# Thirty-six transposes of the identity matrix added at the start of TensorE's program

## The chip, the cores and the metric

The kernel runs on one core of one Trainium2 chip. Its time is the device time of one execution in microseconds (us). A core has five engines with a queue of instructions each: TensorE (PE: matmuls and transposes, with PEld for its weight loads), VectorE (DVE), ScalarE (ACT), GpSimd (POOL) and SyncE (SP, which issues the DMAs here). An engine takes its instructions strictly in the order in which they are written, and semaphores hold it where it needs another's result.

TensorE's clock has two levels, 1.2 and 2.4 GHz. The profile has a column for the granted clock, in which 1.00 is the full level and 0.50 the half level.

## The reference, cut to what matters

One layer of a transformer over x, 2048 tokens of 256 features, all in float32: half of a feed-forward part, attention with 16 heads, half of the same feed-forward part again.

```python
def _L0_ffn_ref(x, gate_W_packed, gate_scales, up_W_packed, up_scales, down_W_packed, down_scales):
    # each weight is a 4-bit code, looked up in a table of 16 values, times the scale of its block of 32
    Wg = dequant_nvfp4(gate_W_packed, gate_scales)
    Wu = dequant_nvfp4(up_W_packed, up_scales)
    Wd = dequant_nvfp4(down_W_packed, down_scales)
    gate = jnp.einsum('th,nh->tn', xt, Wg)
    up = jnp.einsum('th,nh->tn', xt, Wu)
    gelu = jnp.tanh(0.7978845608028654 * (gate + 0.044715 * gate ** 3)) * gate * 0.5 + gate * 0.5
    out = jnp.einsum('tn,hn->th', gelu * up, Wd)
...
x = x + 0.5 * _L0_ffn_ref(_layernorm(x, axis=-1), ...)
x = x + _L0_attn_ref(_layernorm(x, axis=-1), ...)      # causal softmax attention, 16 heads of 16
x = x + 0.5 * _L0_ffn_ref(_layernorm(x, axis=-1), ...)
```

## The kernel before, in words

Tokens are worked on in four blocks of 512 (`NB = 4`), and each block as four tiles of 128. The hidden 2048 columns of the feed-forward part are 16 steps `q` (`NQ = 16`) of 128. The weights of the feed-forward part come as packed codes and are decoded in 12 jobs (`JOBS = 3 * NG`): one job is a quarter of the gate, the up or the down matrix. Everything is issued from Python loops that are written out in full, so an engine's order is the order in which its own function calls its helpers; nothing reorders it.

One decoding job `n` passes through three engines:

- ACT takes the low bytes of the codes (`take_byte`, L1177) and spreads the scales (`widen`, L1190 and L1194).
- PE turns the codes (`turn_codes`, L730, four bf16 transposes against `identb`) and the scales (`turn_scales`, L739, four float32 transposes against `ident`).
- ACT copies the turned codes out of PSUM (L1201). DVE decodes them (L1432 to L1437), and multiplies by the turned scales, which it reads from PSUM (L1445; L1453 for the first 128 columns of jobs 0 and 1).
- ACT rounds that to the high part of the weight (L1207, L1212), and DVE takes the difference as its low part (L1460, L1466).

At the start DVE also takes the layer norm of block 0 (L92, L1478, L1482, L1492, L1498, which writes `xb`), PE turns `xb` with eight float32 transposes (`turn(0)`, L123), ACT copies them out as the high part of `xt` (L1229), and DVE makes its low part (L1505). PE's first real matmuls, `gate_up` (L779: six matmuls of 512 columns for one half step), need `xt` and the weights of jobs 0 and 1. Behind them come ACT's gelu (L1235, preceded once by the load of its table), DVE's products (L1515, L1510), ACT's L1241, and PE's `down` (L794).

In DVE's program the order of the start is: norm of block 0, decode and first scale of job 0, the same of job 1, low part of `xt`, low parts of the first weights, then the rest of jobs 0 and 1 (`scale_weight`, `weight_low`), and then, step by step, one more job beside each step of block 0.

GpSimd makes `ident` (L653, L655) and its bf16 copy `identb` (L658); the semaphore `ident` counts these three. PE waits for 3 before anything else.

PSUM is one tensor of eight banks of 512 float32 columns. Bank 0 is first written by `gate_up(0, 0, 0)`; the transposes of jobs 0 and 1 use banks 1, 3, 4 and 5 (`decode_banks`), and `turn(0)` uses 6 and 7.

Later, from about 340 us on, the attention over pairs of tiles begins (scores L875, row maxima's products L903, weighting with the values L964, transposes of its output L976), beside the last projections (L826, L838), whose results go through DRAM before the late keys can be used.

Of the kernel before, what the change touches and what calls it, by code (L numbers as in the profile page):

```python
# [16 lines left out]
P = 128  # L17
# [35 lines left out]
def build_program(nc, h, Wq, bq, Wk, bk, Wv, bv, Wo, bo, gW, gS, uW, uS, dW, dS, out):  # L53
# [6 lines left out]
    with outer:  # L60
# [11 lines left out]
        ident = sb("ident", [P, P], F32)  # L72
# [7 lines left out]
        psum = outer.enter_context(nc.psum_tensor("psum", [P, 8, BT], F32))  # L80
# [38 lines left out]
        def turn_tensor(xb, bank):  # L119

            for pl in range(PL):
                for i in range(SUB):
                    last = nc.tensor.transpose(psum[:, bank + pl, i * P:(i + 1) * P],  # L123
                                               xb[:, i, pl::PL], ident[:, :])
            return last


        def program(s, t):
# [18 lines left out]
            def xt_bank(use):  # L147
                return {0: 6, Q_USE[NB - 1]: 0}.get(use, 4)
# [233 lines left out]
            with ExitStack() as st:  # L382
# [90 lines left out]
                with nc.Block() as block:  # L473
# [249 lines left out]
                    def _(pe):  # L723

                        def turn_codes(n):
                            pe.wait_ge(s["byte"], n + 1)
                            if n >= 2:
                                pe.wait_ge(s["turned"], n)
                            for i in range(GT):
                                last = nc.tensor.transpose(psum[:, decode_banks(n)[0], i * HALF:(i + 1) * HALF].bitcast(BF16),  # L730
                                                           byte[:, n % 2, i * P:(i + 1) * P], identb[:, :])
                            last.then_inc(s["turned_c"], 1)

                        def turn_scales(n):
                            pe.wait_ge(s["wide"], 2 * n + 2)
                            if n >= 2:
                                pe.wait_ge(s["weight"], n)
                            for i in range(GT):
                                last = nc.tensor.transpose(psum[:, decode_banks(n)[1], i * P:(i + 1) * P], wide[:, n % 2, i, :],  # L739
                                                           ident[:, :])  # L740
                            last.then_inc(s["turned_s"], 1)


                        def turn(use):
                            kind, b = NORMS[use]
                            pe.wait_ge(s["xb"], use + 1)
                            if use == 1:
                                pe.wait_ge(s["weight"], JOBS)
                                pe.wait_ge(s["turned"], JOBS)
                            elif kind == "F" and b >= 2:  # L750
                                pe.wait_ge(s["full"], NU * (b - 1))
                                pe.wait_ge(s["v"], SUB * (b - 1))
                            elif (kind, b) == ("Q", 0):
                                pe.wait_ge(s["wfull"], 3)
                            elif kind == "Q" and b < NB - 1:
                                pe.wait_ge(s["max_read"], sum(n for (e, q), n in EARLY_SLOTS.items() if (e, q) < (b + 1, 5)))
                                pe.wait_ge(s["x_free"], sum(1 for e, q in EARLY_TURNS if (e, q) < (b + 1, 5)))
                            elif (kind, b) == ("Q", 3):
                                pe.wait_ge(s["product"], LAST)
                            if use:  # L760
                                pe.wait_ge(s["xt_lo"], use)
                            turn_tensor(xb, xt_bank(use)).then_inc(s["xt_turned"], 1)

                        def gate_up(b, q, m):
                            k = b * NQ + q
                            if k >= 2:
                                pe.wait_ge(s["product"], k - 1)
                            elif k == 1:
                                pe.wait_ge(s["weight"], 2)
                                pe.wait_ge(s["turned"], 2)  # L770
                            g, o = q // GT, (q % GT) * P
                            if k == 0:
                                pe.wait_ge(s["first_w_lo"], m + 1)
                            elif b == 0 and (q == 1 or q % GT == 0):
                                pe.wait_ge(s["w_lo"], 3 * g + m + 1)
                            n = 0
                            for pl in range(PL):
                                for a, c in PASSES:
                                    last = nc.tensor.matmul(psum[:, 2 * m + q % 2, :],  # L779
                                                            w_part[a][:, 3 * g + m, pl, o:o + P], xt[:, b % 2, c, pl, :],  # L780
                                                            start=(n == 0), stop=(n == 5))
                                    n += 1
                            last.then_inc(s["gu"], 1)
# [59 lines left out]
                        def project(b, part):  # L843

                            unit(NU * b + part)
                            if part < 2:
                                rows_of_v(SUB * b + 2 * part)
                                rows_of_v(SUB * b + 2 * part + 1)
# [83 lines left out]
                        def early_step(b, q, u):  # L932

                            if u < 2 or u in early_at[2, 13][0] or u in early_at[3, 11][0]:
                                done = 1 if u < 2 else 2 if b == 2 else 3
                                pe.wait_ge(s["full"], NU * done)
                                pe.wait_ge(s["v"], SUB * done)
                                if done == 2:
                                    pe.wait_ge(s["xt_lo"], F_USE[NB - 1] + 1)
                            slot_step(early, u)  # L940
# [100 lines left out]
                        def down2(b, q):  # L1041
# [9 lines left out]
                            for i in range(SUB):  # L1051
# [6 lines left out]
                                if i % 2 == 1:  # L1058
                                    last.then_inc(t["down"], 1)

                        pe.wait_ge(s["ident"], 3)
                        for n in range(2):
                            turn_codes(n)
                            turn_scales(n)
                        turn(0)
                        for b in range(NB):
                            pe.wait_ge(s["xt_lo"], F_USE[b] + 1)
                            for q in range(NQ):
                                n = JOB_OF.get(q) if b == 0 else None
                                if n is not None:  # L1070
                                    turn_codes(n)
                                for u in early_at[b, q][0]:
                                    early_step(b, q, u)
                                gate_up(b, q, 0)
                                if n is not None:
                                    turn_scales(n)
                                for u in early_at[b, q][1]:
                                    early_step(b, q, u)
                                gate_up(b, q, 1)
                                if b == 0 and q == 14:  # L1080
                                    turn(F_USE[1])
                                if b == 1 and q == 0:
                                    turn_weight(0)
                                    turn_weight(1)
                                if b == 1 and q == 2:
                                    turn_weight(2)
                                if b and q == 5:
                                    turn(Q_USE[b - 1])
                                if b and 7 <= q <= 10:
                                    project(b - 1, q - 7)  # L1090
                                if 0 < b < NB - 1 and q == 11:
                                    turn(F_USE[b + 1])
                                for u in early_at[b, q][2]:
                                    early_step(b, q, u)
                                if q >= 2:
                                    down(b, q - 2)
                                elif b:
                                    down(b - 1, NQ - 2 + q)
# [771 lines left out]
```

## Time and profile before

| | |
|---|---|
| median of 3 runs | 1051.04 us (1050.92 to 1051.94) |
| the profiled execution | 1051.94 us |
| its span, first to last instruction | 1050.2 us |
| mean granted clock of TensorE | 0.997 |
| busy: PE / DVE / ACT / POOL | 1010.4 / 696.6 / 553.4 / 98.4 us |
| instructions: PE / DVE / ACT / POOL | 9514 / 1605 / 1008 / 337 |
| chain of waits, share of the span | PE 83%, DVE 8%, ACT 4%, issue 2%, DMA 2% |

The span is 1.7 us shorter than the profiled execution's own time; that remainder lies outside the recorded instructions. The profiled execution is the longest of the three. TensorE is busy for 96% of the span, and its least busy slices are the first (6 tenths) and a few of 9 tenths. The chain of waits is followed back from the last instruction; an engine that is not in it over some stretch costs nothing there by being idle.

A busy time is the sum of the recorded durations with overlaps counted once; a row's duration is that of the instruction from its start to its modelled end, and neighbouring matmuls overlap, so the distance from start to start is shorter than the duration.

### The profile page before, as it was taken

The page shows a single profiled execution, that of the slowest core. Times are in us where ns is not written, and L with a number is a line of the kernel's source. Part 1 is how long each engine was busy: PE and PEld are TensorE (multiplying, and loading weights), DVE is VectorE, ACT ScalarE, POOL GpSimd, SP SyncE. Part 2 cuts the span into 40 slices and gives each one's busy share as a digit, 9 for nine tenths or more (in the row PEclk, how much of TensorE's full clock was granted, in tenths as well). Part 3 has the DMA queues.
Part 4 walks back from the last instruction along what each step waited for, and adds up shares of the span by engine and source line. Part 5 has one row for each costly group of instructions (what it writes and reads, how often), then busy time and mean ns, then how long its engine had stood idle before and what let it go on. Part 6 is the DMA issues. An engine that isn't in the chain of part 4 may idle for free.

```text
span 1050.2 us, 23390 instructions
## 1 busy us (share of the span) xinstructions
PE 1010.4 (96%) x9514; PEld 698.5 (67%) x9514; DVE 696.6 (66%) x1605; ACT 553.4 (53%) x1008; POOL 98.4 (9%) x337
## 2 busy tenths in 40 slices
PE   6999999999999899989999999999999989999998
PEld 4888888887887444348877774444444434588887
DVE  7986545657647678755778877889889851443333
ACT  6754442442343667753322226787887877633332
POOL 0000000000000336320000000121021111100000
PEclk9999999999999989999999999999999999999999
DMA  7000043043031363121000002121210100000000
GB/s 208 2 20 17 2 138 74 1 139 74 1 81 61 86 165 94 52 58 36 1 1 21 1 1 63 34 46 38 57 38 3 22 3 1 2 1 1 21 1 21
DMA packets 85283, 44.20 MB, mean 42 GB/s; under 512 B 48056, under 2 KB 85176, under 8 KB 85176
## 3 DMA queue, kind: packets, MB, share of 16 engines
q1 hardware_dynamic: 85176, 42.71, 15.7%
q8 instruction: 75, 1.23, 0.5%
q14 instruction: 32, 0.26, 0.1%
HBM read 25.63 MB, written 16.78 MB: 40 GB/s over the span
## 4 chain that ended last, share of the span: by engine, by line
PE 83%; DVE 8%; ACT 4%; issue 2%; DMA 2%; SPq 0%; POOL 0%; ACTq 0%; DVEq 0%; POOLq 0%
PE psum L1034 17%; PE psum L779 15%; PE psum L875 10%; PE psum L964 9%; PE psum L1053 8%; PE psum L794 8%; PE psum L903 7%; PE psum L899 3%; DVE attn_part_max L1571 3%; ACT attn_prob L1362 2%; PE psum L826 1%; PE psum L123 1%; PE psum L1009 1%; DMA qk_rows<-qkv_parts 1%; PE psum L976 1%
## 5 line engine op out<-in xcount | busy, mean ns | idle before, releaser
L1357 ACT ACTIVATE attn_prob<-psum 128x512 f32<-128x512 f32 (+3 forms) x508 | 236.6, 543 | 71.2 <-PE psum L875 69.2
L1571 DVE TENSOR_REDUCE attn_part_max<-psum 128x1 f32<-128x512 f32 x384 | 241.8, 684 | 31.7 <-PE psum L899 16.5
L779 PE MATMUL psum<-ffn_xt,all_w_hi 128*128 128x512 f32 x512 | 166.8, 407 | 0.0
L964 PE MATMUL psum<-attn_prob,attn_vals 128*32 128x512 f32 (+3 forms) x1280 | 146.0, 531 | 4.1 <-POOL attn_prob L693 3.6
L1574 DVE CUSTOM_DVE_ANT_0 attn_junk<-psum,attn_mask 128x128 bf16<-128x128 f32 (+3 forms) x256 | 116.1, 489 | 42.5 <-PE psum L903 25.8
L1398 ACT ACTIVATE ffn_act_out<-psum 128x512 f32<-128x512 f32 x64 | 38.3, 599 | 142.7 <-PE psum L1034 142.0
L1053 PE MATMUL psum<-all_w_hi,ffn_inner 128*128 128x256 f32 x512 | 103.3, 287 | 0.2
L779 PEld LDWEIGHTS psum<-ffn_xt,all_w_hi 128*128 128x128 f32 x512 | 92.3, 191 | 16.6
L779 PE MATMUL psum<-ffn_xt,all_w_lo 128*128 128x512 f32 x256 | 101.5, 396 | 0.0
L794 PE MATMUL psum<-all_w_hi,ffn_inner 128*128 128x256 f32 x512 | 100.7, 282 | 0.3 <-DVE all_x L1522 0.2
L693 POOL TENSOR_SCALAR_AFFINE_SELECT attn_prob<-attn_prob 128x128 f32<-128x128 f32 x256 | 72.7, 299 | 264.2 <-ACT attn_prob L1357 203.2
L1235 ACT ACTIVATE ffn_act_out<-psum 128x512 f32<-128x512 f32 x64 | 38.2, 597 | 96.8 <-PE psum L779 96.4
L1510 DVE TENSOR_TENSOR ffn_inner<-ffn_act_out,ffn_inner 128x512 fp32r<-128x512 f32 x64 | 44.1, 690 | 65.4 <-ACT ffn_inner L1241 65.1
L1034 PE MATMUL psum<-ffn_xt_odd,all_w_hi 128*128 128x512 f32 x256 | 85.2, 414 | 0.0
L794 PEld LDWEIGHTS psum<-all_w_hi,ffn_inner 128*128 128x128 f32 x512 | 82.6, 189 | 3.4 <-issue 1.1
L1053 PEld LDWEIGHTS psum<-all_w_hi,ffn_inner 128*128 128x128 f32 x512 | 82.9, 189 | 2.1 <-DVE ffn_inner L1673 0.6
L1034 PE MATMUL psum<-ffn_xt_even,all_w_hi 128*128 128x512 f32 x256 | 83.5, 407 | 0.2 <-DVE ffn_xt_even L1668 0.2
L1678 DVE TENSOR_TENSOR ffn_act_out<-ffn_act_out,psum 128x512 f32<-128x512 f32 x64 | 43.8, 685 | 58.9 <-ACT ffn_act_out L1398 58.5
L1404 ACT ACTIVATE ffn_inner<-ffn_act_out 128x512 fp32r<-128x512 f32 x64 | 40.4, 631 | 63.5 <-PE psum L1053 53.4
L1053 PE MATMUL psum<-all_w_lo,ffn_inner 128*128 128x256 f32 x256 | 71.4, 279 | 0.0
L794 PE MATMUL psum<-all_w_lo,ffn_inner 128*128 128x256 f32 x256 | 71.3, 278 | 0.0
L1362 ACT ACTIVATE attn_prob<-psum 128x1024 f32<-128x1024 f32 (+3 forms) x66 | 53.6, 868 | 22.3 <-PE psum L875 21.9
(166 smaller groups left out, 1640.5 us busy)
## 6 DMA issues: line engine op xcount, KB each, us to landing
qk_rows<-qkv_parts SPq DMA_DIRECT2D x16, 384.0 KB, 2.6
qk_rows<-qkv_parts SPq DMA_DIRECT2D x16, 256.0 KB, 3.0
attn_q_early<-qk_rows SPq DMA_DIRECT2D x8, 384.0 KB, 4.0
attn_k_early<-qk_rows SPq DMA_DIRECT2D x8, 384.0 KB, 4.0
attn_vals<-v_rows SPq DMA_DIRECT2D x48, 64.0 KB, 3.7
attn_q_more<-qk_rows SPq DMA_DIRECT2D x8, 384.0 KB, 3.5
attn_k_more<-qk_rows SPq DMA_DIRECT2D x7, 384.0 KB, 4.6
attn_k_late<-qk_rows SPq DMA_DIRECT2D x6, 384.0 KB, 3.6
```

The costliest lines, as they stand in the source:

```text
L693: nc.gpsimd.affine_select(out=tile, in_=tile, compare_op=ALU.is_ge, fill=0.0, base=0, pattern=[[1, P]], channel_multiplier=-1).then_inc(s[ ...
L779: last = nc.tensor.matmul(psum[:, 2 * m + q % 2, :], w_part[a][:, 3 * g + m, pl, o:o + P], xt[:, b % 2, c, pl, :], start=(n == 0), stop=(n ...
L794: last = nc.tensor.matmul(psum[:, ACC + i // 2, (i % 2) * H:(i % 2 + 1) * H], inner[:, a, q % 2, i * P:(i + 1) * P], w_part[e][:, 3 * (c / ...
L875: last = nc.tensor.matmul(psum[r:r + 32, score_bank(n), at:BT], keys(key_load(g, c))[part, j, o * P + r:o * P + r + 32], queries(g)[part, ...
L903: last = nc.tensor.matmul(psum[k:k + 32, max_bank(n), 0:cols], queries(g)[0:KR, hd, i * P + k:i * P + k + 32], keys(r)[0:KR, hd, 0:cols], ...
L964: last = nc.tensor.matmul(psum[32 * hd:32 * hd + 32, O0, at:BT], vals[:, key_slot(r) * SUB + kb % SUB, VALUES_AT[hd]:VALUES_AT[hd] + 32], ...
L1034: last = nc.tensor.matmul(psum[:, 2 * m + q % 2, :], w_part[a][:, 3 * g + m, pl, o:o + P], xt2[b % 2][:, c, pl, :], start=(n == 0), stop=( ...
L1053: last = nc.tensor.matmul(psum[:, ACC + i // 2, (i % 2) * H:(i % 2 + 1) * H], inner2[:, a, q % 2, i * P:(i + 1) * P], w_part[e][:, 3 * (c ...
L1357: nc.scalar.activation(prob[:, n % PRING, at:BT], psum[:, score_bank(n), at:BT], ACT.Exp).then_inc(s["exp"], 1)
L1362: nc.scalar.activation(prob[:, n % PRING:n % PRING + 2, at:BT], psum[:, bank:bank + 2, at:BT], ACT.Exp).then_inc(s["exp"], 2)
L1571: nc.vector.tensor_reduce(to, psum[:, bank, :], AX.X, ALU.max).then_inc(s["max_read"], 1)
L1574: nc.vector.tensor_tensor_reduce(out=junk[:, hd % 2, 0:cols], in0=psum[:, bank, 0:cols], in1=mask[:, BT - cols:BT], scale=1.0, scalar=STAR ...
```

## The change

One helper and two calls of it in TensorE's program. `keep_awake(count)` issues `count` float32 transposes, each with the identity matrix as both operands, into the first 128 columns of PSUM bank 0. No instruction reads these columns before `gate_up(0, 0, 0)` overwrites them, and the new transposes signal no semaphore.

```diff
+                        def keep_awake(count):
+
+                            for _ in range(count):
+                                nc.tensor.transpose(psum[:, 0, 0:P], ident[:, :], ident[:, :])
+
                         pe.wait_ge(s["ident"], 3)
+                        keep_awake(22)
                         for n in range(2):
                             turn_codes(n)
                             turn_scales(n)
                         turn(0)
+                        keep_awake(14)
                         for b in range(NB):
                             pe.wait_ge(s["xt_lo"], F_USE[b] + 1)
```

TensorE's program at its start, before the change: the transposes of the codes and the scales of jobs 0 and 1, the eight of `turn(0)`, the codes of job 2, and the first matmuls.

```order
L730 MATMUL psum<-all_identb,decode_byte 128x128 x4
L739 MATMUL psum<-all_ident,attn_q_early 128x128 x4
L730 MATMUL psum<-all_identb,decode_byte 128x128 x4
L739 MATMUL psum<-all_ident,attn_q_early 128x128 x4
L123 MATMUL psum<-all_ident,ffn_xb 128x128 x8
L730 MATMUL psum<-all_identb,decode_byte 128x128 x4
L779 MATMUL psum<-ffn_xt,all_w_hi 128x512 x2
```

The same place in the changed kernel (there the new transposes are at line 1064).

```order
L1064 MATMUL psum<-all_ident 128x128 x22
L730 MATMUL psum<-all_identb,decode_byte 128x128 x4
L739 MATMUL psum<-all_ident,attn_q_early 128x128 x4
L730 MATMUL psum<-all_identb,decode_byte 128x128 x4
L739 MATMUL psum<-all_ident,attn_q_early 128x128 x4
L123 MATMUL psum<-all_ident,ffn_xb 128x128 x8
L1064 MATMUL psum<-all_ident 128x128 x14
L730 MATMUL psum<-all_identb,decode_byte 128x128 x4
L779 MATMUL psum<-ffn_xt,all_w_hi 128x512 x2
```

Twenty-two instructions stand ahead of everything that TensorE did, and fourteen between the transposes of block 0 and those of job 2; the order of the rest, on TensorE and on the other engines, is what it was. (Behind line 1061 each line number of the changed kernel is higher by 7.)

## Rows read from the trace of the kernel before

**Rows 1.** Chain of waits in order of time: start, us, what holds the chain.

```profile
1.89 4.50 DMA decode_early_codes<-in_L_ffn_gate_W_packed
6.42 0.64 ACT decode_byte L1177
7.19 0.60 PE psum L730 x4
...
10.62 1.72 PE psum L123 x8
...
12.36 1.03 ACT ffn_xt L1229
...
13.41 0.42 DVE ffn_xt L1505
...
25.57 1.14 DVE decode_weight L1445
...
26.85 0.30 PE psum L739
```

**Rows 2.** Busy time in three stretches: from:to length, PE, PEld, DVE, ACT, POOL.

```profile
5.44:27.22 21.78, 16.59 (x78) 12.91 (x79) 21.02 (x50) 16.04 (x28) 0.00 (x0) 1.00 0.75 211
7.95:13.40 5.45, 4.12 (x20) 3.15 (x18) 5.22 (x16) 3.55 (x7) 0.00 (x0) 1.00 1.13 326
13.40:26.80 13.40, 11.35 (x50) 8.69 (x50) 13.24 (x23) 10.65 (x19) 0.00 (x0) 1.00 0.53 160
```

**Rows 3.** Timeline of the start: start, us, instruction, [idle before and what ended it].

```profile
1.59 0.29 POOL L658 CAST all_identb<-all_ident 128x128 bf16<-128x128 f32 x1
```

**Rows 4.** Timeline of PE, the start.

```profile
10.41 1.91 PE L123 MATMUL psum<-all_ident,ffn_xb 128*128 128x128 f32 x8
14.70 0.61 PE L730 MATMUL psum<-all_identb,decode_byte 128*128 128x128 bf16 x4 [2.38 <-DVE ffn_xt L1505]
...
19.90 0.70 PE L779 MATMUL psum<-ffn_xt,all_w_hi 128*128 128x512 f32 x2
20.44 0.40 PE L779 MATMUL psum<-ffn_xt,all_w_lo 128*128 128x512 f32 x1
```

**Rows 5.** Timeline of ACT and DVE, the start.

```profile
11.36 0.42 ACT L1212 ACTIVATE all_w_hi<-decode_weight 128x256 fp32r<-128x256 f32 x1 [1.13 <-DVE decode_weight L1453]
...
12.89 0.42 DVE L1453 SCALAR_TENSOR_TENSOR decode_weight<-attn_q_early,psum 128x256 f32<-128x256 f16 x1
...
17.82 0.58 ACT L1201 ACTIVATE decode_turned<-psum 128x512 uint16<-128x512 bf16 x1
...
19.45 1.28 ACT L1235 ACT_TABLE_LOAD   x1
20.87 0.60 ACT L1235 ACTIVATE ffn_act_out<-psum 128x512 f32<-128x512 f32 x1
...
21.62 0.68 DVE L1515 TENSOR_TENSOR ffn_act_out<-ffn_act_out,psum 128x512 f32<-128x512 f32 x1
```

**Rows 6.** Durations in ns, min/median/max: L123 at the start and in all; L779 at the start and from 21 us.

```profile
L123 PE MATMUL psum<-all_ident,ffn_xb x8: 421/421/421, 10.4 to 11.9; 128*128 128x128 f32 x8
...
L123 PE MATMUL psum<-all_ident,ffn_xb x96: 270/283/421, 10.4 to 951.1; 128*128 128x128 f32 x96
...
L779 PE MATMUL psum<-ffn_xt,all_w_lo x3: 628/628/628, 16.1 to 19.5; 128*128 128x512 f32 x3
...
L779 PE MATMUL psum<-ffn_xt,all_w_lo x34: 388/394/398, 21.4 to 59.6; 128*128 128x512 f32 x34
```

**Rows 7.** Timeline of PE around 346 us.

```profile
346.58 1.22 PE L123 MATMUL psum<-all_ident,ffn_xb 128*128 128x128 f32 x8 [1.60 <-DVE ffn_xb L1498]
```

**Rows 8.** PE's longest wait behind 30 us.

```profile
368.42 0.62 PE L903 MATMUL psum<-attn_k_early,attn_q_more 96*32 96x512 bf16 x4 [2.90 <-DVE attn_part_max L1571]
```

**Rows 9.** PE in stretches: from:to length, busy, granted clock, DMA share, GB/s.

```profile
365.50:368.40 2.90, 0.02 (x4) 0.97 0.45 132
368.40:375.00 6.60, 6.58 (x72) 0.50 1.17 256
```

**Rows 10.** What PE waited for from 8 to 27.4 us: total, times, longest.

```profile
PE psum L739 <- DVE decode_weight L1445: 0.8, 1, 0.8
```

## The prediction

> **What bounds the kernel now.** I read the page's first part for the whole: TensorE is busy for 96% of the span and holds 83% of the chain, so something that makes TensorE faster where it is the bound would count in full. The change touches only its first 13 us, so the second view is the chain of waits in order of time, from zero to where TensorE takes it over for good. [Rows 1] show it: the codes' DMA until 1.89 + 4.50 = 6.39, ACT's byte copy, then PE from 7.19 (codes and scales of two jobs, then the eight transposes of block 0) until 10.62 + 1.72 = 12.34, ACT's copy of `xt`, and from 13.41 DVE, with one short turn of ACT, until 25.57 + 1.14 = 26.71. Only at 26.85 does PE come back into the chain, released by the DVE multiplication L1445. Before that PE had stood idle for 0.8 us for the same reason [rows 10].
>
> The third view is the busy time in stretches, since a chain names one engine even where two are tied. From the arrival of x at 5.44 until 27.22 DVE is busy 21.02 of 21.78 us; in 7.95 to 13.40, where the chain names PE and ACT, it is busy 5.22 of 5.45; and in 13.40 to 26.80, 13.24 of 13.40 [rows 2]. DVE is the bound of the whole start, and PE only looks like one in its first half. In steps: DVE ends its second L1453 at 12.89 + 0.42 = 13.31 [rows 5], and starts L1505 at 13.41, when ACT's copy of `xt` has ended. So the PE route is late by 0.10 us, and no more.
>
> **The clock at the start.** The granted clock reads 1.00 from the first microsecond, but the durations do not agree with that column here. A `gate_up` matmul of 512 columns takes 628 ns between 16.1 and 19.5 us, and 394 ns from 21.4 us on; a transpose of `turn(0)` takes 421 ns at 10.4 us [rows 6], and eight of the same take 1.22 us in all at 346.58 [rows 7], against 1.91 at 10.41 [rows 4]. I read these as the lower level (1.2 GHz) until about 19.9 us and the higher one (2.4 GHz) after it: the pair at 19.90 takes 0.70 us for two [rows 4]. The change is therefore aimed at something that is there: about 5.1 us of transposes and 5.2 us of first matmuls run at the half level.
>
> **The change part by part.**
>
> *The 22 ahead of the first codes.* They start when `identb` is made: 1.59 + 0.29 = 1.88 [rows 3], so near 1.93. The pace of such transposes at the lower level is (1.91 - 0.42) / 7 = 0.213 us from start to start [rows 4, 6]. The last starts at 1.93 + 21 x 0.213 = 6.40, and the queue is free at 1.93 + 22 x 0.213 = 6.62. The first codes can be turned at 7.19 [rows 1], so the cover is 7.19 - 6.62 = 0.57 us: ACT's wait for the codes' DMA hides all 22. Without that cover they would cost 4.7 us. The bound on the bad side is that nothing overlaps: 22 x 0.421 = 9.26, end at 11.19, and 4.0 us late. I take no cost, since seven intervals of the same shape ran at 0.213. Were the clock to rise among them, the cover grows.
>
> *What a higher clock gives before 13.4 us.* Suppose that it has risen by 7.19. The pace falls to (1.22 - 0.28) / 7 = 0.134 us (eight in 1.22 us, one lasting 0.283 in the median of all 96 [rows 6, 7]), so `turn(0)` shrinks from 1.91 to 1.22 us, and the four transposes of scales ahead of it shrink from 4 x 0.213 to 4 x 0.134, or 0.3 us. PE would finish `turn(0)` 0.7 + 0.3 = 1.0 us earlier, near 11.3. What is late next is ACT: its L1212 ends at 11.36 + 0.42 = 11.78 [rows 5], so the copy of `xt` starts at about 11.8 instead of 12.36 and ends 0.56 us earlier. But then DVE is late: it is busy until 13.31 and starts L1505 at 13.33 instead of 13.41. The gain that reaches the chain is 0.08 us. L1453 does not move: what it waits for was there, DVE having been busy without a break but 0.23 us in that stretch [rows 2].
>
> *What it gives from 13.4 to 26.85.* PE's matmuls would run at 394 instead of 628 ns, for 5.2 us. DVE was idle for 13.40 - 13.24 = 0.16 us in all [rows 2], and part of that is ACT's. PE merely waits longer than its 0.8 us [rows 10] before 26.85. Gain between 0 and 0.16, taken as 0. An earlier gelu is no way around this: its table is being loaded from 19.45 to 20.73 [rows 5], so it could start 0.14 us earlier at best, in front of a DVE that is full.
>
> *The 14 behind `turn(0)`.* They signal nothing and stand between `turn(0)` and the codes of job 2, which can start at 14.70 because DVE's L1505 frees them [rows 4]. At the higher level they take 14 x 0.134 = 1.9 us from about 11.2 and end near 13.1, inside the time in which PE is idle anyway (2.38 us, to 14.70). At the lower level they take 14 x 0.213 = 2.98 us from 10.41 + 8 x 0.213 = 12.11, and end at 15.10: the codes are 0.40 us late. Behind them are queued `gate_up` of step 0 and the scales of job 2. ACT takes the turned codes only at 17.82 [rows 5], so these do not matter. The `gate_up` pair does: before, its last matmul ended at 20.44 + 0.40 = 20.84 [rows 4], ACT's gelu began at 20.87, lasted 0.60 to 21.47, and DVE used it at 21.62 [rows 5]. With PE 0.40 us late, gelu ends at 21.87 and DVE starts at about 21.89 instead of 21.62, 0.27 us late with no slack behind it. So the cost is 0 with the clock up and 0.27 us with the clock low. Without any overlap 14 would take 14 x 0.421 = 5.9 us and end at 18.0, 3.3 us late; 0.13 of it is swallowed, which leaves 3.2. I take the first value, zero, since the forecast has the clock up; the pace of seven such intervals speaks against the last.
>
> *After 27 us* not one instruction differs, and the clock is at its higher level in either kernel (but for one stretch, in the rivals). The additions cost no DMA and no semaphore.
>
> **Sum.** Against the profiled execution: 1051.94 - 0.08 = 1051.86, of which the span is 1050.1. The profiled execution is 0.90 us above the median of its three runs, so the median to expect is 1051.04 - 0.08 = 1050.96, say **1051.0 us**. The best that the start could give is the idle time of DVE in both stretches, 0.23 + 0.16 = 0.4 us.
>
> **The rivals.**
>
> *The change does not do what it says: the clock stays low.* From 7.19 to 12.34 PE did little but transposes, 24 of them, and their duration at the end is still that of the lower level [rows 1, 6]; then 5.2 us from 14.70 with real matmuls in them were enough for the rise at 19.9 [rows 4]. So transposes may be the wrong work. Against that, the 5.1 us had short gaps in them and stood between two idle stretches, while now 4.7 us without a gap stand ahead of them. If the clock stays low, the first part gives 0, the 14 delay the first matmuls by 0.40 us, and 0.27 of it reaches the chain: 1051.04 + 0.27 = 1051.3. The Trainium skill has a rule that speaks for this rival: "TensorE: Matmul & The Clock Gate", Part 4 (PE-mode transpose), says that transposes are not counted as TensorE activity in the way matmuls are, so that the full clock doesn't engage for them. By that rule the time is the 1051.3 of this rival, by its opposite the 1051.0 of the forecast. This trace agrees as far as it goes, with 421 ns at the end of 5.1 us of transposes, but has no gapless run of them.
>
> *The first codes come late (the slow side).* The place is the 22, and the price is one to one: a late L730 passes through ACT's copy, the second codes, `turn(0)` and ACT's `xt` into DVE, which has no slack behind it. It decides from a pace of (7.19 - 1.93) / 22 = 0.239 us, only 12% above my 0.213, and a loss of more than 0.2% (2.1 us) needs 0.239 + 2.1 / 22 = 0.33 us. For it speaks that all 22 write the same PSUM columns and read one tile as both operands, which no row shows; against it, the eight of `turn(0)` write neighbours in one bank, with `ident` as one operand, and keep to 0.213. With no overlap at all it gives 1051.0 + 4.0 = 1055.0. At a pace of 0.25 it would be 0.2 us, not to be seen.
>
> *The clock falls elsewhere (the fast side).* Behind a wait of 2.90 us PE runs from 368.4 to 375.0 at a granted clock of 0.50 [rows 8, 9]: 6.6 us of work that takes 3.3 at the full clock, on a chain that is all PE's there. The wait of 1.60 us at 346.58 brought no fall [rows 7]. If the changed kernel escaped the fall, it would be near 1051.0 - 3.3 = 1047.7. The change moves nothing there but the time, by less than 0.1 us, and the three runs lie within 1.0 us of each other, so this fall hardly comes and goes.
>
> **How the numbers follow.** The measurement of this kernel can tell about 0.2%, or 2.1 us, from no change. The forecast (clock up early, hidden by DVE) has 0.48, the clock that stays low 0.43, the late codes 0.05 (a loss above 2.1 us in 0.03 of it), the other fall 0.04. The first two both mean no change and hold 0.91. With a spread of 1.0 us in three runs of the same kernel, a best case of -0.4 from DVE's idle time, and some lateness of the first codes or the 14, the range is 1049.9 to 1052.3. Faster by more than 0.2%: 0.04. Slower by more than 0.2%: 0.04. Within: 0.92.
>
> **What the profile after would show.** The 22 start near 1.93 and end before 7.19 (wrong: PE's first codes start later than 7.2, and DVE's L1505, now L1512, later than 13.4). If the clock rose, `turn(0)` takes 1.2 us for its eight and the first `gate_up` matmuls take about 394 ns; if it did not, 1.9 us and 628. In either case DVE's busy time between 5.4 and 27 us stays at 21.0 us, PE's idle time before the scales at about 26.8 grows from 0.8 us (clock up) or shrinks to about 0.7 (clock low: 0.27 later at its end, 0.40 at its beginning), and this take-over by PE moves from 26.85 to 26.8 or to 27.1. The forecast is wrong if the take-over moves by more than 0.5 us, which would mean that DVE was not the bound of the start, or if the time changes through the stretch at 368 us.

## The result, and the profile after

| | before | after |
|---|---|---|
| median of 17 runs each | 1051.34 us (1049.90 to 1052.71) | 1049.28 us (1048.29 to 1050.31) |
| ratio | | 0.9983, 95% interval 0.9977 to 0.9990 |
| the profiled execution, its span | 1051.94, 1050.2 us | 1049.06, 1047.3 us |

By the two medians the change makes the kernel 2.1 us faster (0.20%); the measured ratio puts it at 0.17%, or 1.8 us, and its interval does not reach 1. The forecast was 1051.0 us, with a range of 1049.9 to 1052.3: the measured median lies 0.6 us below its lower end. The gain is small but real, and it is not where the prediction looked.

The start first. TensorE's timeline of the changed kernel:

```profile
1.94 4.44 PE L1064 MATMUL psum<-all_ident 128*128 128x128 f32 x22 [1.94 <-POOL all_identb L658]
7.08 0.40 PE L730 MATMUL psum<-all_identb,decode_byte 128*128 128x128 bf16 x4 [0.69 <-ACT decode_byte L1184]
...
9.74 1.12 PE L123 MATMUL psum<-all_ident,ffn_xb 128*128 128x128 f32 x8
10.70 1.69 PE L1064 MATMUL psum<-all_ident 128*128 128x128 f32 x14
14.48 0.40 PE L730 MATMUL psum<-all_identb,decode_byte 128*128 128x128 bf16 x4 [2.09 <-DVE ffn_xt L1512]
14.80 0.74 PE L779 MATMUL psum<-ffn_xt,all_w_hi 128*128 128x512 f32 x2
...
16.15 0.63 PE L779 MATMUL psum<-ffn_xt,all_w_lo 128*128 128x512 f32 x1
...
26.63 0.63 PE L739 MATMUL psum<-all_ident,attn_q_early 128*128 128x128 f32 x4 [1.12 <-DVE decode_weight L1452]
```

The 22 end 0.7 us before the first codes. The clock is up when these come: four L730 take 0.40 us instead of 0.61, and eight L123 take 1.12 instead of 1.91 [rows 4]. It does not stay up. Behind the idle 2.09 us, and 1.5 us of work after them, it falls, as the stretch from 16 to 19 us shows (columns: from:to length, busy, granted clock, DMA share, GB/s):

```profile
16.00:19.00 3.00, 2.82 (x10) 0.50 1.10 348
20.00:27.00 7.00, 5.87 (x35) 1.00 0.01 4
```

None of that counts for much: TensorE (PE) takes over the chain at 26.63 us instead of 26.85 [rows 1], 0.22 us earlier, and it had waited 1.12 us for it instead of 0.8 [rows 10].

So 0.22 of the 2.9 us between the two spans come from the first 27 us. I set each of TensorE's 9514 old matmuls and transposes beside itself in the other trace, and took the difference of the two start times. It is -0.21 us at 30 us, -0.41 at 100 and -0.44 at 310, goes to -1.31 at 310.96 and to -1.79 at 316.18 (times of before), and then to -2.90 between 368 and 376 us, where it stays to the end. The 0.2 us between 30 and 310 us gather in steps of 0.04; two traces of unchanged code, set beside that of before in the same way, have 0.1 and 0.25 of them too (e1, and e4 up to there, below). Two places hold the rest, 1.35 and 1.1 us.

**The first place** is a write of q and k to DRAM. SyncE's issues in before, with the landing times of the DMAs issued in 300 to 307 us behind them:

```profile
301.32 2.75 SPq L502 DMA_DIRECT2D qk_rows<-qkv_parts  x3
304.12 1.13 SPq L506 DMA_DIRECT2D v_rows<-qkv_rows_v  x2
```

```profile
q8 instruction: 1, 0.02, 1.2%
...
qk_rows<-qkv_parts SPq DMA_DIRECT2D x1, 128.0 KB, 4.2
```

and in after:

```profile
300.88 1.55 SPq L502 DMA_DIRECT2D qk_rows<-qkv_parts  x3
302.47 1.42 SPq L506 DMA_DIRECT2D v_rows<-qkv_rows_v  x2
```

```profile
qk_rows<-qkv_parts SPq DMA_DIRECT2D x1, 128.0 KB, 2.9
```

The three issues take 2.75 us before and 1.55 after, and the third write lands 4.2 us after its issue instead of 2.9. The row "q8 instruction" says what else moved in before, and is absent after: one load of 16 KB of instructions. The single DMA records put it at 302.36 us in before, just when the third write is issued; in after the one that answers to it is at 296.40. Who waits for the landing is ACT, which may not overwrite the buffer earlier; in before, and in after:

```profile
306.58 0.63 ACT L1265 ACTIVATE qkv_parts<-qkv_full 128x512 bf16<-128x512 f32 x1 [2.49 <-DMA qk_rows<-qkv_parts]
```

```profile
304.78 0.63 ACT L1272 ACTIVATE qkv_parts<-qkv_full 128x512 bf16<-128x512 f32 x1 [1.14 <-DMA qk_rows<-qkv_parts]
```

ACT's next evacuation (L1258) is late by as much, and PE needs it. In before and in after:

```profile
310.96 0.39 PE L899 MATMUL psum<-attn_k_early,attn_q_more 96*128 96x512 bf16 x1 [0.70 <-ACT qkv_full L1258]
```

```profile
309.65 0.39 PE L899 MATMUL psum<-attn_k_early,attn_q_more 96*128 96x512 bf16 x1
```

A second wait follows in before and is gone in after; it makes the step at 316.18:

```profile
316.18 0.49 PE L899 MATMUL psum<-attn_k_more,attn_q_more 96*128 96x128 bf16 x2 [0.38 <-DVE attn_part_max L1574]
```

Every trace below that has the first wait has this one too (0.38 to 0.39 us), and no other has it. How DVE comes to be late there I have not followed.

**The second place** is the fall of the clock of [rows 8, 9]. It is there after, too, behind the same wait of 2.9 us, but the lower level is granted for 3.4 us by the clock's records and not for 6.8. Two stretches of after:

```profile
366.60:370.90 4.30, 4.27 (x52) 0.61 1.18 242
370.90:372.00 1.10, 1.10 (x36) 0.98 1.14 249
```

### The profile page after: what moved, and what is told of

It is laid out like the page before. It is cut to its first block, busy times and chain, and to the rows that moved or that the text cites. A ratio compares the mean times of both kernels' runs of the same rounds, so it can differ in the third digit from the quotient of the medians.

```text
span 1047.3 us, 23461 instructions
## 1 busy us (share of the span) xinstructions
PE 1012.5 (97%) x9550; PEld 701.3 (67%) x9550; DVE 696.3 (66%) x1605; ACT 553.2 (53%) x1008; POOL 98.4 (9%) x337
## 3 DMA queue, kind: packets, MB, share of 16 engines
q8 instruction: 75, 1.23, 0.5%
## 4 chain that ended last, share of the span: by engine, by line
PE 86%; DVE 8%; ACT 3%; issue 2%; DMA 1%; POOL 0%; SPq 0%; ACTq 0%; POOLq 0%; DVEq 0%
PE psum L1034 17%; PE psum L779 16%; PE psum L875 10%; PE psum L964 9%; PE psum L794 8%; PE psum L1053 8%; PE psum L903 7%; PE psum L899 3%; DVE attn_part_max L1578 3%; PE psum L826 2%; ACT attn_prob L1369 2%; PE psum L1009 1%; PE psum L838 1%; PE psum L123 1%; PE psum L976 1%
## 5 line engine op out<-in xcount | busy, mean ns | idle before, releaser
L779 PE MATMUL psum<-ffn_xt,all_w_hi 128*128 128x512 f32 x512 | 165.9, 405 | 0.0
L779 PEld LDWEIGHTS psum<-ffn_xt,all_w_hi 128*128 128x128 f32 x512 | 91.8, 190 | 16.7
L779 PE MATMUL psum<-ffn_xt,all_w_lo 128*128 128x512 f32 x256 | 101.3, 396 | 0.0
```

The costliest lines, as they stand in the source:

```text
L779: last = nc.tensor.matmul(psum[:, 2 * m + q % 2, :], w_part[a][:, 3 * g + m, pl, o:o + P], xt[:, b % 2, c, pl, :], start=(n == 0), stop=(n ...
```

## The experiments

Eleven kernels were run, in three groups (e1 to e4, e5 to e8, e9 to e11) on three chips, each beside its own runs of before (medians of 27, 30 and 24 runs: 1050.94, 1050.96 and 1050.63 us, against 1051.34 in the first comparison). The medians of before thus differ by 0.7 us among themselves, so gains of different groups compare to a few tenths at best. The theories: **A**, the clock at the start is worth more than one profile of before shows; **B**, the gain lies in the shorter fall behind 365 us; **C**, it lies in the landing at 306 us by chance; and from the second group on **D**: it lies in that landing, and not by chance, because added instructions move the loads of TensorE's program.

| run | what is added to before | median, us | minus its before | ratio, 95% interval |
|---|---|---|---|---|
| e1 | nothing | 1050.59 | one run | |
| e2 | 22 transposes | 1049.20 | -1.74 | 0.9978 to 0.9996 |
| e3 | 14 transposes | 1049.25 | -1.69 | 0.9973 to 0.9991 |
| e4 | 20 transposes at 365 us | 1049.46 | -1.48 | 0.9978 to 0.9996 |
| e5 | 36 tiny matmuls | 1049.52 | -1.44 | 0.9977 to 0.9994 |
| e6 | 128 tiny matmuls | 1051.72 | +0.76 | 1.0001 to 1.0018 |
| e7 | 22 + 14 transposes, 92 tiny | 1050.94 | -0.02 | 0.9991 to 1.0009 |
| e8 | 22 + 14, and 20 at 365 us | 1047.93 | -3.03 | 0.9964 to 0.9984 |
| e9 | 6 tiny | 1049.25 | -1.38 | 0.9977 to 0.9995 |
| e10 | 14 tiny | 1049.16 | -1.47 | 0.9977 to 0.9995 |
| e11 | 36 tiny, and 20 at 365 us | 1047.78 | -2.85 | 0.9962 to 0.9983 |

What decides the gain at 311 us, read from one trace of each (load: start of the 16 KB load that stands nearest to the writes; issue: the one of SP's five DMA issues that is longest against its usual 0.36 to 0.69 us; landing: of the third write of q and k; wait: PE's, ahead of its first L899 behind 309 us, L902 in e4):

```
          added instructions   load      longest issue   landing  wait
before            0           302.36     3rd, 1.82 us      4.2    0.70
e1                0           302.54     4th, 1.36         4.4    0.88
e4                0 so far    302.15     3rd, 2.39         4.8    1.25
e9               12           300.88     2nd, 1.19         2.3    none
e10              28           299.44     none              2.9    none
e3               28           300.04     none              2.9    none
e2               44           298.42     none              2.9    none
after, e5        72           296.40, .76  none            2.9, 2.8  none
e7              256           302.66     4th, 1.68         4.4    0.83
e6              256           303.00     3rd, 2.11         4.5    0.99
```

The aligned start times give the price of the wait. Between 309 and 317 us TensorE gains 1.3 to 1.4 us on the trace of before in after, e2, e3, e5, e9 and e10, and loses 0.1 to 0.6 on it in e1, e4, e6 and e7. But for that and for the falls of the clock these traces do not part, though all of the loads behind the added instructions have moved: up to 310 us the difference of each to before stays within 0.3 us of what it was at 30, and behind 376 us within 0.15 us of what it was there.

### e1 to e4: which part, and where

e1 is before once more. e2 keeps only the first call, e3 only the second:

```diff
+                        keep_awake(22)     # e2 only
...
+                        keep_awake(14)     # e3 only
```

> The kernel of before, unchanged, for one more profile. Theory A (the clock's rises and falls come at another point of the program in every run, and in most runs of before the first rise comes later than the 20.0 us of the one profile): the first rise lies anywhere between about 16.5 and 23.5 us, and PE takes over the chain at 26.85 us where the rise is by 20 us and later, by up to 1.7 us, where it comes at 23.5. Theory B (the gain of the change lies in the fall of the clock behind the wait at 365 us, 6.8 us at the lower level before and 3.4 after): that fall again lasts 6.8 us. Theory C (the gain in the middle, 1.4 us by 316 us, is the landing of one DMA): PE's wait of 0.7 us ahead of L899 at 310.96 comes again.

> Only the 22 transposes ahead of the first codes. Theory A: nearly the whole gain, 1.5 to 2.0 us below before, since the clock is up when the codes come. Theory B: the fall at 365 us decides, so this kernel has 3.4 us of it in some runs and 6.8 in others, and its median is as much below before as chance makes it; the start alone gives 0.2 us. Theory C: 0.2 us below before. In all of them the 22 end before 7.2 us.

> Only the 14 transposes behind those of block 0. Theory A: PE is busy from 7.2 us on with only short gaps, so the rise comes somewhat earlier than in before in some runs: 0 to 1.5 us below before, less than e2. Theories B and C: between 0 and 0.3 us slower than before, since the 14 at the lower level end at 15.1 us and push the first matmuls back by 0.4 us.

In e1 the clock's records show it up already from 10.7 to 14.1 us, earlier than theory A had it, and again from 17.6 on, and PE takes over at 26.59 us. So even the 0.2 us of the start are within what before does by itself in one of its runs, and theory A, which wanted a later take-over in other runs, got nothing. e1 had the held issue and the wait again (the 0.88 us of the table), while e2 and e3 both had neither, and each has nearly the whole gain alone. e2's -1.74 us is the number that theory A had forecast, but its take-over at 26.57 us is that of e1. e3 is the telling one: it does nothing before 12 us, PE takes over at 26.87 us, 0.02 later than before, and still it is 1.7 us faster, outside what any of the three theories had for it. The 22 and the 14 act at different places, and each alone gives nearly all of it. In e2 the fall behind 365 us lasted 6.8 us as in before, so theory B does not explain e2's gain either.

e4 fills the wait at 365 us, in `maxima`, with transposes of the identity into the score bank that is written next:

```diff
+                            if n == bridge:
+                                pe.wait_ge(s["exp"], 27)
+                                keep_awake(20, score_bank(4 * 7 + 1))
```

> The kernel of before with 20 transposes of the identity put into the wait at 365 us (behind the scores of step 7, head 0, into the score bank that is written next, once its last exponentials are out). Nothing at the start. Theory B: no fall of the clock behind 365 us, so 1.7 to 3.3 us below before, and a smaller spread. Theories A and C: the fall goes too, and its price with it, since that is read from the trace; but then the gain of the change at the start is separate, and this kernel's start is as slow as before's (PE's take-over at 26.85 us or later).

The fall is gone: the stretches that answer to [rows 9] are

```profile
365.50:368.40 2.90, 2.59 (x28) 1.00 0.37 117
368.40:375.00 6.60, 6.16 (x116) 1.00 1.17 261
```

and the gain is 1.48 us, a little under the 1.7 to 3.3 that theory B had put there. It is a separate gain: e4's load of 302.15 us still falls on the third write, whose issue took 2.39 us. The aligned start times price the fall: between 367 and 376 us e4 gains 2.5 us on before, whose fall lasts 6.8 us, and the traces with a fall of 3.4 us gain 0.9 to 1.4, so the longer fall costs 2.5 us and the shorter one 1.0 to 1.6.

### e5 to e8: the loads of TensorE's program

The traces so far had one thing in order: the load of 302.36 us came at 300.04 with 28 instructions added (each transpose is a weight load and a matmul), at 298.42 with 44 and at 296.40 with 72, 0.08 to 0.09 us earlier for each. In before the load ahead of that one starts at 281.39 us, 21.0 us or 256 times 0.082 us earlier: PE's own pace there, so these loads are taken to be PE's. The Trainium skill, "Runtime: NRT & Kernel Launch" (Instruction fetch mechanics), says that an engine's instructions are fetched in blocks of 16 KB, 256 instructions, and that the cost of going from one block to the next is mostly hidden. The trace agrees on the size: 75 packets of 16 KB in before, and the 256 just reckoned. On the cost it does not agree for this one load, which is behind 1.4 us. The size gives a test: 256 added instructions must bring the loads back to where they were.

The padding is a matmul of 32 columns into bank 0, which nothing reads then:

```diff
+                        def tiny(count):
+                            for _ in range(count):
+                                nc.tensor.matmul(psum[0:32, 0, 0:32], identb[:, 0:32], identb[:, 0:32], start=True, stop=True)
...
+                        tiny(36)           # e5; e6: 90 here, and 38 behind turn(0)
```

> The kernel of before with 36 tiny matmuls (32 rows by 32 columns of bf16, into the unused bank) where the change has its 22 transposes, and nothing behind the block's transposes. It adds the 72 instructions (36 weight loads, 36 matmuls) that the change adds, with about 1 us of work instead of 6. Theory D (the loads of PE's program): PE's program is fetched 16 KB at a time, and each added instruction moves every later fetch ahead in the program; in before the fetch at 302.4 us falls into SP's issue of the writes of q and k (its third DMA is held 1.82 us instead of 0.62), and with 14, 22 or 36 transposes added it comes 2 to 6 us earlier and misses it. So this kernel is 1.0 to 1.7 us below before, with a fetch near 296.5, an issue of 0.62 us, and PE's wait ahead of the L899 of 311 us gone. Theory A (clock at the start): the clock rises as late as in before, so no gain, 0 to 0.3 us.

> The same with 128 tiny matmuls, 90 in front and 38 behind the block's transposes: 256 instructions, 16 KB, so that the fetches cut PE's program where they cut that of before. Theory D: the fetch near 302 us is back, with the held issue and PE's wait at 311 us; the time is that of before within 0.5 us, and 1.0 to 1.5 us above e5. Theory A: this kernel has more work at the start than e5 and should be as fast as e5 or faster.

e7 is the changed kernel with `tiny(20)` behind its 22 and `tiny(72)` behind its 14:

> The changed kernel (22 and 14 transposes) with 92 tiny matmuls more, 20 behind the 22 and 72 behind the 14, in time in which PE is idle: 256 instructions added in all. Theory D: the changed kernel's gain goes, but for the 0.2 us of the start: fetch near 302 us, issue held, 0.2 to 0.6 us below before and 1.2 to 1.8 above the changed kernel. Theories A and B: as fast as the changed kernel, 1.7 to 2.1 us below before.

e5 gains 1.44 us with hardly any work, and its clock at the start behaves as in e1 (up from 10.6 to 14.0 us and from 17.4 on, take-over at 26.59). e7 is the changed kernel with everything that it does for the clock, and has lost its gain to the last 0.02 us, even the 0.2 us that theory D had left it. In e7's trace the clock was up from 7.4 to 369 us without a break and PE took over at 26.59, so the start was as good as it gets. But the load is back:

```profile
300.98 1.55 SPq L502 DMA_DIRECT2D qk_rows<-qkv_parts  x3
302.57 2.31 SPq L506 DMA_DIRECT2D v_rows<-qkv_rows_v  x2
```

```profile
q8 instruction: 1, 0.02, 1.1%
...
qk_rows<-qkv_parts SPq DMA_DIRECT2D x1, 128.0 KB, 4.4
```

```profile
310.74 0.39 PE L899 MATMUL psum<-attn_k_early,attn_q_more 96*128 96x512 bf16 x1 [0.83 <-ACT qkv_full L1272]
```

This time the load met the fourth issue, the first of v, and the third write landed late all the same, as in e1. So the write is late without its own issue being held. That the load and the write share a DMA engine would explain it; the records do not say which engine moved what, so this is not shown. e6 came out 0.3 us above its expectation, and 2.2 us above e5 instead of 1.0 to 1.5. Its padding was not free: the second codes and PE's take-over came 0.6 us later than in before (27.44 us), which with the load back gives +0.76.

> The changed kernel with the 20 transposes in the wait at 365 us as in the fourth run. If the causes add up (start 0.2, fetch 1.4, fall of the clock 1.5 on average), it is 2.7 to 3.5 us below before and beats the changed kernel by about 1.5. If a fetch lands on another issue because 40 more instructions stand ahead of the later ones, less.

e8 is 3.03 us below before, as expected, and beats the changed kernel by 1.0 us across groups (3.03 - 2.06), where 1.5 was expected; from e5 to e11 the fill is worth 1.41. Within what these medians tell, that is what it is worth in e4 (1.48).

### e9 to e11: how much of a shift, and whether the transposes matter

> The kernel of before with 6 tiny matmuls at its start: 12 instructions. Between e5 and before a fetch moved by about 0.08 us for each instruction, so the fetch of 302.4 us comes at about 301.4 and still lies among SP's five issues (300.9 to 305). Theory D: one of them is held by 0.7 to 1.8 us as before, so the time is that of before within 0.5 us. Any theory by which just any work at the start helps: about as fast as e5.

> The same with 14 tiny matmuls, 28 instructions, as many as the 14 transposes of the third run have, with almost no work in them. Theory D: fetch near 300.0 us, over by 301.0, no issue held, 1.0 to 1.7 us below before, as the third run was. If the clock at the start had a part in the third run's gain, less than that.

> The 36 tiny matmuls at the start and the 20 transposes in the wait at 365 us. If the clock at the start is worth 0.2 us at most and in some runs, this is within 0.4 us of e8, 2.6 to 3.2 us below before, with the fetch near 296.5 us and no fall of the clock behind 365 us. If the change's transposes at the start matter beyond the moved fetch, e8 stays clearly ahead.

e10 answers e3: 14 tiny matmuls for 14 transposes, 1.47 us against 1.69. e9 missed what I expected of theory D. Six tiny matmuls moved the load to 300.88 us, not 301.4, and it held the second issue (1.19 us instead of 0.49); yet the third write landed in time and nothing waited at 311 us:

```profile
301.02 2.14 SPq L502 DMA_DIRECT2D qk_rows<-qkv_parts  x3
303.21 1.17 SPq L506 DMA_DIRECT2D v_rows<-qkv_rows_v  x2
...
309.79 0.39 PE L899 MATMUL psum<-attn_k_early,attn_q_more 96*128 96x512 bf16 x1
```

So a held issue alone did no harm there. e9's load ran from 300.88 to 302.08 us and was over when the third write was issued, at 302.66. In the five traces with the wait the load starts between 302.1 and 303.0, with the third write issued at 301.9 to 302.9, and runs while that write is under way. This reading of e9 was made after its result; no further run tests it. e11 is as fast as e8, with 36 tiny matmuls in place of the change's 36 transposes: 2.85 against 3.03 us below before. Beyond the moved load, waking the clock at the start is worth 0.2 us or nothing.

## Why the prediction was wrong, point by point

**The step that failed** is "After 27 us not one instruction differs [...] The additions cost no DMA and no semaphore." From this the prediction put the change's effect behind 27 us at nothing. The additions bring no further DMA (75 loads in either trace), but they move those that are there: TensorE's program is itself fetched by DMA, the page of the profile had that row all along (queue q8, 75 loads, 1.23 MB), and 72 instructions at its head bring the later loads forward. One of them then misses a write that a chain of ACT and PE hangs on. That is worth 1.35 us between 309 and 317 us of the first two traces, and 1.4 to 1.7 us in the medians (e2, e3, e5, e9, e10), more than the 0.6 us by which the range was missed. The padding shows the cause both ways: e5 has the gain without the work, e7 the work without the gain. The changed kernel's 2.06 us against e5's 1.44 stay open; 0.4 of the difference lies between the two medians of before. No rival held the mechanism.

**DVE bounds the start**: right. With the clock up for every transpose PE took over 0.22 us earlier, with it up from the first codes on (e7) 0.26, and in the unchanged e1 0.26 too.

**The 0.08 us of an earlier `xt`** was too small a term. L1505 (now L1512) started at 13.20 us, and not at 13.33: here DVE started it 0.08 us before the recorded end of the instruction ahead (12.86 + 0.42 = 13.28), while I had put 0.02 us behind that end. And x itself had landed 0.03 us earlier. The trace gives 0.22 in place of 0.08.

**The 22 are hidden**: right, they took 4.44 us in all where a pace of 0.213 us gives 4.9, the clock having risen among them, and the slow side's rival did not come.

**The clock**: up at the codes, as forecast, at odds with the rival and with the page behind it, "TensorE: Matmul & The Clock Gate" of the Trainium skill, by which transposes would not raise it. Here nothing but transposes had run when L730 took 0.40 us instead of 0.61; the trace decides against that rule. The rival's own evidence, transposes still slow after 5.1 us of them, does not come in every run either. In e1, the same program, the clock rose at 10.7 us with only transposes run:

```profile
10.34 1.28 PE L123 MATMUL psum<-all_ident,ffn_xb 128*128 128x128 f32 x8
```

I had also expected the first `gate_up` at 394 ns. It began so (0.39 us at 15.38), but ran at 628 from 16.15 us, since the clock had fallen. That cost next to nothing, DVE being the bound: e7, where it stayed up, took over 0.04 us earlier.

**The 14 are hidden**: right in both cases that ran. In e3 they took 1.93 us and ended before 14.1 (the clock rose among them).

**The fall behind 365 us**: I priced it at 3.3 us and held that it hardly comes and goes. It comes in every trace without the fill, but its length differs: 6.8 us in before and e2, 3.4 in after and in e1, e3, e5, e6, e7, e9 and e10. In the two first profiles that difference makes about 1.1 of the 2.9 us between the spans, and the unchanged e1 has the short fall as well, so it needs no change to come. e5's trace has one more, from 345.1 to 348.5 us, which costs it 1.1 us. Taking the fall of 365 us away altogether is worth 1.0 to 1.5 us in the median (e8 against the change; e4; e5 to e11), under half of my price: the fall of 6.8 us costs 2.5 us and not 3.3, and in most traces it is the short one.

## What to carry to other kernels

Before saying that code added at one end of a program cannot act at the other, find the rows of the instruction loads: on an engine with a long unrolled program they are DMAs of 16 KB at places that the instruction count sets, and one that falls on a DMA for which other engines wait can delay it (here one of 75 did, for 1.4 us of 1050). Test a suspected effect of this kind with padding: as many instructions without the work, and then enough to fill a whole load, which must bring the old time back. And when an idle engine before a stretch is to be kept warm, do it where that engine is the bound: here at 365 us, not at the start, where another engine sets the pace.

## What the runs showed of the hardware

- A load of 16 KB of instructions is one packet of 0.9 to 2.2 us. While one ran, an issue of SyncE that otherwise took 0.49 to 0.68 us took 1.2 to 2.4 us (before, e1, e4, e6, e7, e9), and except in e9 a 128 KB write landed 4.2 to 4.8 us after its issue instead of 2.8 to 2.9.
- Float32 transposes of the identity alone brought TensorE's clock from 1.2 to 2.4 GHz: it rose at 5.7 us, among the 22 that began at 1.94.
- In the changed kernel the clock fell behind an idle 2.09 us, and at 365 us behind 2.90 us; 20 transposes in the latter kept it at 1.00.
- How the load delays the write is open. In e9 an issue was held and the write landed in time; in e7 and e1 the write was late though its own issue was not held.
